# First expert routing in eight turns of four tiles instead of four turns of eight, with the identity matrix on a semaphore of its own

## The diff under test

A group of the first routing has four tiles instead of eight, so there are eight groups. Each group is one transposed bank, one copy and one set of logits. A group waits for the quarter of x that holds it (two groups share one). The identity matrix is loaded first and has its own semaphore: TensorE starts when it is there, and waits for the other five constants only ahead of the first logits. The table of expert numbers is half as wide.

```diff
-        "c_iota_wide": np.tile(np.arange(E), (P, 2 * TPC, 1)).astype(f),
+        "c_iota_wide": np.tile(np.arange(E), (P, TPC, 1)).astype(f),
...
-        GT = 2 * TPC
+        GT = TPC
         GROUPS = TILES // GT
...
         def routing_vector(v, s, q):
             def rows_of(g):
-                v.wait_ge(loaded[g], 16)
+                v.wait_ge(loaded[g * GT * XLOADS // TILES], 16)
                 for t in range(g * GT, (g + 1) * GT):
                     ins = tile_stats(t)
-                ins.then_inc(stats_done[0], CHUNKS // XLOADS)
+                ins.then_inc(stats_done[0], 1)
                 norm_vector(v, s, norm, g * GT, (g + 1) * GT)
-                for m in (2 * g, 2 * g + 1):
-                    route_rows(v, q, 0, m)
+                route_rows(v, q, 0, g)
...
             def copies(g):
                 norm_scalar(act, norm, g * GT, (g + 1) * GT)
-                for m in (2 * g, 2 * g + 1):
-                    route_copy(act, q, 0, m, XT[m % 2])
+                route_copy(act, q, 0, g, XT[g % 2])
...
         def routing_tensor(pe, s, q):
             for g in range(GROUPS):
-                for m in (2 * g, 2 * g + 1):
-                    if m >= 2:
-                        pe.wait_ge(q.xf_ready, m - 1)
-                    route_turn(pe, q, 0, m, XT[m % 2])
-                for m in (2 * g, 2 * g + 1):
-                    route_logits(pe, q, 0, m, LG[g % 2], m % 2 * TPC * E)
+                wait_for(pe, q.xf_ready, g - 1)
+                route_turn(pe, q, 0, g, XT[g % 2])
+                if g == 0:
+                    pe.wait_ge(first_loaded, FIRST)
+                route_logits(pe, q, 0, g, LG[g % 2], 0)
                 if g:
                     route_prefix(pe, q, 0, g - 1, GT, A[(g - 1) % 2][:, 0:GT * E])
...
-        loads = [(ident, "c_ident"), (mix0.wr, "m0_wr"), ...
+        loads = [(mix0.wr, "m0_wr"), ...
...
-        first_loaded = sem("first_loaded")
+        first_loaded, ident_loaded = sem("first_loaded"), sem("ident_loaded")
...
         @block.tensor
         def _(pe):
-            pe.wait_ge(first_loaded, FIRST)
+            pe.wait_ge(ident_loaded, 16)
...
         @block.scalar
         def _(act):
+            nc.scalar.dma_start(ident[:], dram["c_ident"]).then_inc(ident_loaded, 16)
             for dst, name in loads:
                 nc.scalar.dma_start(dst[:], dram[name]).then_inc(first_loaded, 16)
```

More of the change, by code:

```diff
@@ L156, in stage_sem @@
             return sem(f"{stage}_{name}")
-        x_done = [sem(f"x_done_{i}") for i in range(7)]
+        x_done = [None] + [sem(f"x_done_{i}") for i in range(1, 7)]
         stats_done = [sem(f"stats_done_{i}") for i in range(7)]
@@ L2175, in build @@
         stored = sem("stored")
-        loads = [(ident, "c_ident"), (mix0.wr, "m0_wr"), (iota_wide, "c_iota_wide"), (before_b, "c_before_b"), (ones_b, "c_ones_b"), (aside, "c_aside")]
+        loads = [(mix0.wr, "m0_wr"), (iota_wide, "c_iota_wide"), (before_b, "c_before_b"), (ones_b, "c_ones_b"), (aside, "c_aside")]
         late = [(ones, "c_ones"), (ident_b, "c_ident_b"), (sel_b, "c_sel_b"), (iota, "c_iota"), (mix1.wr, "m1_wr"), (route_bias, "route_bias"),
```

## What the kernel has to compute

```python
# L0_ffn, called on layernorm(x), N = 4096 tokens, E = 8 experts, K = 2
cap = int(N * K * 1.25 / E)
logits = x @ Wg.T
top_v, top_i = top_k(logits, K)
gates = softmax(top_v)
flat_e = top_i.reshape(N * K)
onehot = one_hot(flat_e, E, dtype=int32)
pos = cumsum(onehot, axis=0) - 1          # place of each choice within its expert
keep = pos_f < cap
exp_batches = zeros((E, cap, d)).at[flat_e, pos_safe].set(x[tok], mode='drop')
# then the two matmuls of each expert, and the weighted sum of the two chosen outputs
x = x + 0.5 * L0_ffn(layernorm(x))        # layer 1 of 6
...                                       # attention, L0_ffn, L1_ffn, delta attention, L1_ffn
```

## The kernel as it stood

| | before |
|---|---|
| median of the timed runs | 1864.97 us |
| the profiled execution's own time | 1867.9 us |
| its span in the profile | 1866.1 us |
| TensorE busy | 1245.4 us (67%) |
| VectorE busy | 1241.7 us (67%) |
| GpSimd busy | 844.6 us (45%) |
| ScalarE busy | 714.8 us (38%) |
| of the chain that ended last, GpSimd's first scatters (L1888) | 4% of the span |
| mean granted TensorE clock | 0.829 |

### Profiler output for the unedited kernel

The page is one execution under the profiler, slowest core; times in us unless marked ns, Lnnn a source line. Parts: engine busy times, 40 slices in busy tenths (PEclk is TensorE's granted clock), DMA queues, the critical chain, the costliest instruction groups (busy, mean ns, idle before and its releaser), DMA issues.

```text
span 1866.1 us, 23784 instructions
## 1 busy us (share of the span) xinstructions
PE 1245.4 (67%) x6177; PEld 929.4 (50%) x6177; DVE 1241.7 (67%) x4089; ACT 714.8 (38%) x1476; POOL 844.6 (45%) x843
## 2 busy tenths in 40 slices
PE   4049769999999957957889998910001000599998
PEld 3048637776676646845667764400001000377776
DVE  7325466667776653536788766579999988466765
ACT  2137534444444425735565644500000000256564
POOL 3755580322231124555777550045555555165554
PEclk9999968999898978978999998955555555599999
DMA  9123210000000002320000004910001001000000
GB/s 339 48 70 104 82 36 4 21 18 18 15 24 12 12 15 82 103 70 18 20 19 16 1 1 92 182 19 1 1 1 46 1 1 35 11 7 6 11 11 12
DMA packets 85250, 73.98 MB, mean 40 GB/s; under 512 B 18111, under 2 KB 78915, under 8 KB 83588
## 3 DMA queue, kind: packets, MB, share of 16 engines
q1 hardware_dynamic: 76068, 55.59, 11.5%
q0 software_dynamic: 8192, 16.79, 3.1%
q10 hardware_dynamic: 864, 0.20, 0.1%
HBM read 37.43 MB, written 35.13 MB: 39 GB/s over the span
## 4 chain that ended last, share of the span: by engine, by line
PE 60%; DVE 21%; issue 9%; POOL 5%; DMA 3%; ACT 2%; DVEq 0%; ACTq 0%; SPq 0%; POOLq 0%
PE bank L645 7%; PE bank L646 7%; PE bank L647 7%; PE bank L918 5%; PE bank L945 5%; DVE s_m_memory L1598 5%; POOL slots_in L1888 4%; PE bank L2078 3%; PE bank L2080 3%; PE bank L2079 3%; PE bank L929 3%; DVE s_scratch L1585 2%; DVE s_scratch L1588 2%; DVE bank L1593 2%; PE bank L1369 2%
## 5 line engine op out<-in xcount | busy, mean ns | idle before, releaser
L359 POOL TENSOR_TENSOR s_h_low<-s_hf,s_h_high 128x512 fp32r<-128x512 f32 (+1 forms) x288 | 353.0, 1230 | 300.8 <-ACT s_h_high L355 300.1
L1888 POOL DMA_INDIRECT slots_in<-s_queries,s_to_slot x128 | 127.8, 999 | 365.8 <-DVE s_to_slot L1838 329.5
L583 ACT ACTIVATE s_ga<-bank 128x512 f32<-128x512 f32 x192 | 114.7, 597 | 189.2 <-PE bank L647 187.2
L355 ACT CAST s_h_high<-s_hf 128x512 fp32r<-128x512 f32 (+1 forms) x288 | 169.9, 590 | 28.7 <-DVE s_hf L1999 19.1
L1041 ACT ACTIVATE s_scratch<-bank,s_negm 128x128 f32<-128x128 f32 (+1 forms) x320 | 108.4, 408 | 161.6 <-DVE s_negm L1127 160.9
L645 PE MATMUL bank<-s_x_high,s_m_high 128*128 128x512 f32 x384 | 159.5, 415 | 0.0
L646 PE MATMUL bank<-s_x_low,s_m_high 128*128 128x512 f32 x384 | 155.2, 404 | 0.0
L647 PE MATMUL bank<-s_x_high,s_m_low 128*128 128x512 f32 x384 | 154.6, 403 | 0.0
L1403 PE MATMUL bank<-s_wo,s_scratch 128*128 128x128 f32 x64 | 13.4, 404 | 206.5 <-DMA s_scratch<-by_channel_o 206.5
L918 PE MATMUL bank<-s_scratch 128*128 128x512 f32 x224 | 133.3, 679 | 0.9 <-ACT s_scratch L1022 0.9
L1670 POOL TENSOR_TENSOR s_qS<-s_m_memory,s_scratch 128x2048 f32<-128x2048 f32 x16 | 64.9, 4056 | 149.9 <-DVE s_m_memory L1598 149.9
(11 more groups left out here) (292 smaller groups left out, 3499.0 us busy)
## 6 DMA issues: line engine op xcount, KB each, us to landing
s_qS<-slots_in SPq DMA_DIRECT2D x32, 256.0 KB, 3.1
slots_out<-s_ab_s SPq DMA_DIRECT2D x32, 256.0 KB, 2.4
slots_in<-s_hf SPq DMA_DIRECT2D x5, 1024.0 KB, 11.1
s_m_weights<-m_weights SPq DMA_DIRECT2D x3, 1024.0 KB, 13.6
s_m_weights<-m_weights SPq DMA_DIRECT2D x1, 2304.0 KB
s_x<-x SPq DMA_DIRECT2D x4, 512.0 KB, 10.7
slots_in<-s_queries,s_to_slot POOLq DMA_INDIRECT x128
s_qS<-slots_in SPq DMA_DIRECT2D x16, 128.0 KB, 2.3
```

Source lines behind the costliest of these rows:

```text
L355: return copy(high, whole)
L359: return eng.tensor_tensor(low, whole, high.bitcast(F32), ALU.subtract)
L583: nc.scalar.activation(ga[:, j % 2, :], A[j % 2][:], mix.func).then_inc(q.ga_ready, 1)
L1888: nc.gpsimd.indirect_dma_start(slots_in, bass.IndirectOffsetOnAxis(to_slot[:, t, k:k + 1], 0), xn_ring[:, m, t % TPC, :], None).then_inc(q ...
```

## Timing with the edit

Slower: a run takes 0.62% more time than it did.

The changed kernel took 1878.78 us (median of 6 runs, 1873.64 to 1882.37) against 1866.64 us (median of 6, 1864.25 to 1870.04) for the kernel before: a ratio of 1.0062, 95% interval 1.0044 to 1.008. It is slower by about 0.6%. The profiled execution took 1873.64 us, with a span of 1871.7 us and a mean granted clock of 0.829; it was the fastest of the six, and the slowest had a span of 1880.4 us at a clock of 0.822. So the profile shows 5.6 us of the 12.1 us between the medians, with the clock equal to that of before.

The account below looks back on a forecast made before the run. The prediction took GpSimd's 64 scatters to bound the kernel where the change acts, with the first one waiting for the first slot table. 1865.0 less 3.3 us gave about 1861.7 us, range 1857.5 to 1866.5.

Parts of the forecast that it names:

- GpSimd's 64 scatters alone bound the first part: First routing: the scatters run without a gap, about 1.26 us each, number and pace unchanged; only an earlier first scatter wins.
- the first slot table would be ready 3.3 us earlier: First routing: table ready at about 23.0 us instead of 26.3, through shorter norming of the second group and shorter routing.
- 6.0 were estimated: VectorE's routing ahead of the first table: about 6.0 instead of 7.3 us, from smaller operations and half as many logits.
- a turn of four tiles would cost VectorE 9.4 us: After the first table: about 9.4 us a turn against GpSimd's 10.1 for eight scatters, so GpSimd stays fed.
- a VectorE too slow to feed GpSimd: First routing: four-tile turns costing 12.5 us would give about 1875 us; chance of slower by over 0.3%: 0.06.
- the rest of the kernel shifts unchanged: Everything behind the first routing keeps its cost, so the 3.3 us saved there come off the whole time.

## Looking back

### Why the prediction was wrong

The main cause: the change put 148 instructions into VectorE's stream ahead of a loop that it doesn't touch, the scan of the delta attention. Instructions are loaded in packets of 8 KB while the kernel runs, and at its new place the loop needs six of them an iteration instead of five: VectorE waited 5.4 us instead of 2.8 us at each of its six returns. The scan took 14.4 us longer, more than the 4.7 us won in the routing. Two runs show it from both sides. With eight idle instructions added behind the routing, the changed kernel took 1865.62 us, 0.2% less than before instead of 0.6% more. With 20 idle instructions added and nothing else changed, the kernel before took 1882.59 us against 1868.49, ratio 1.0064.

The two terms give 9.7 us net. Measured were 12.1 us between the medians (8 to 15 by the interval of the ratio), and 10.3 us against the 27 executions of the kernel before that were timed later. The profiled execution lost 5.6 us only: it had gained another 4.0 us ahead of the scan, 3.3 of them in the attention at a granted clock of 0.91 instead of 0.89.

- That GpSimd's 64 scatters alone bound the first part, at an unchanged pace, was right: they ran without a gap in both kernels, one every 1.26 us but for three long ones.
- That the first slot table would be ready 3.3 us earlier was right in its kind and a little small: it came 3.9 us earlier, at 22.44 us. Routing took 5.6 us where 6.0 were estimated: VectorE waited 0.32 us for the counting matmul instead of 1.37. The last constant came 0.14 us earlier. Another 0.8 us came from shorter collisions of GpSimd's scatters with VectorE's three large subtractions behind the routing: those three scatters took 6.0 us instead of 6.9. So the scatters ended 4.7 us earlier.
- That a turn of four tiles would cost VectorE 9.4 us, less than GpSimd's 10.1, was right: 9.37 us. The rival that was named, a VectorE too slow to feed GpSimd, didn't come about.
- The step that failed is "the rest of the kernel shifts unchanged". It took code whose source is the same to cost the same. Instead the scan took 364.8 us where it had taken 350.4. The trace of before already held the sign that it need not stay the same: a pause of 2.8 us at each return of the loop that no semaphore explains, and 82 packets of 8 KB on an instruction queue, five of them in each iteration. The forecast neither looked there nor counted the instructions that four more turns add.
- The range, 1857.5 to 1866.5 us, was made from the routing alone. With the place of the loop restored it holds the time: the changed kernel took 1864.04 us with 108 idle instructions and 1865.62 us with eight, 4.45 and 2.87 us less than the kernel before beside them, where 3.3 were forecast.

What didn't cause it: the number of instructions (128 idle ones in the kernel before cost nothing, ratio 1.0005), another rhythm between VectorE and GpSimd or other addresses in SBUF (eight idle instructions change neither the routing nor any table, and took the loss away). Not measured apart is how the 4.7 us divide between the smaller turns and the identity matrix's own semaphore.

The runs themselves give the unit of 128: 20 and 148 added instructions cost the same, 0 and 128 as well, and 128 of them need one packet more. The Trainium skill, page "Trainium Architecture — The Big Picture", section "The software stack", states that instructions have 64 bytes. By that figure, as an estimate, a packet of 8192 bytes holds 128, and the runs agree. The same section of the Trainium skill says that the streams are loaded into each engine's memory when the program is loaded; this trace has instruction packets during the run, six more in the slower scan, and the measurement decides.

### What to carry to other kernels

This loop of 393 instructions on one engine paid for instruction loading in every iteration, and how much depended on where it began; any edit ahead of such a loop on the same engine can move it. So look at "issue" pauses at the loop's return and count the packets of the instruction queues in one iteration, before and after. Not every pause without a named releaser is loading: see what the other engines run during it. If a change gains where it acts and the whole doesn't, add a few idle instructions on that engine in a stretch where it idles, and time that: here eight of them turned a loss of 0.6% into a gain of 0.2%, and without such a run a good change would have been dropped for the wrong reason.

### What the runs showed of the hardware

- The return of a loop of 393 VectorE instructions cost a pause of 2.7 to 3.0 us, with five packets of 8 KB an iteration, in the kernel before, in the same with 128 idle instructions and in the changed kernel with 8 and with 108. It cost 5.2 to 5.5 us, with six packets, in the changed kernel and in the kernel before with 20 idle instructions.
- Adding 128 instructions to the kernel before moved the loop to an equivalent place (350.5 us for the scan against 350.4), adding 20 did not (364.8). In the changed kernel the second part of the pause lies behind the first two register instructions of the loop (1356.31 to 1358.70 us), so by the records the border of what is loaded lies there; eight instructions more put it ahead of the loop. Other places weren't tried.
- A pair of small VectorE operations (line 1588) took 3.1 to 3.6 us instead of 0.35 where it began behind the start of GpSimd's multiply over 128x2048 elements (4.06 us), and its long operation ended 0.02 to 0.03 us after the multiply, in the loop and ahead of it. No packet of queue 14 falls into this pause in the loop. Why this operation is held and its neighbours aren't was not tested.
- The longer pause went into the kernel's time where other engines wait for VectorE: in the scan before, TensorE is busy for 6.7 of 351 us, and GpSimd waits for line 1598 (149.9 us in all before, 164.6 after). How it acts elsewhere was not measured.
